# Attention over pairs of tokens instead of groups of eight, expert slots found tile by tile, and an expert pass that scatter-adds

**Profile.** The page is one execution under the profiler, slowest core; times in us unless marked ns, Lnnn a source line. Parts: engine busy times, 40 slices in busy tenths (PEclk is TensorE's granted clock), DMA queues, the critical chain, the costliest instruction groups (busy, mean ns, idle before and its releaser), DMA issues.

```text
span 2000.3 us, 40508 instructions; the slowest of 8 cores (1920.4 to 2000.3 us)
## 1 busy us (share of the span) xinstructions
PE 1477.2 (74%) x12266; PEld 934.1 (47%) x12266; DVE 973.0 (49%) x1992; ACT 1110.2 (55%) x3048; POOL 656.4 (33%) x571
## 2 busy tenths in 40 slices
PE   0468877878778787788877888887746577777777
PEld 0355554555555555555555555555522233333333
DVE  0345565555555565655556556555567322222222
ACT  0377776777676777777677777767831111111111
POOL 4133232323223222232322323322310345445454
PEclk9967888778788877888888778888867689888889
DMA  9474877768677767563333333332215965566664
GB/s 147 79 134 111 165 146 188 142 168 167 156 170 181 179 157 182 131 151 116 108 92 87 93 96 104 113 112 67 67 49 200 321 204 197 189 201 216 199 207 152
DMA packets 311995, 297.02 MB, mean 148 GB/s; under 512 B 233790, under 2 KB 234814, under 8 KB 311280
## 3 DMA queue, kind: packets, MB, share of 16 engines
q1 hardware_dynamic: 262928, 187.93, 35.8%
q0 software_dynamic: 38176, 106.46, 20.9%
q10 hardware_dynamic: 10688, 0.04, 0.5%
HBM read 171.35 MB, written 137.95 MB: 155 GB/s over the span
## 4 chain that ended last, share of the span: by engine, by line
PE 38%; ACT 21%; DMA 12%; issue 11%; DVE 10%; ACTq 3%; another core or an unknown queue 3%; SPq 2%; DVEq 0%; POOL 0%; POOLq 0%
ACT Kx L705 13%; PE DB L450 10%; PE DB L505 9%; PE DB L638 6%; ACT P L713 6%; DMA WeT<-WXS 5%; PE SB L638 3%; ACTq L655 3%; PE TB L439 2%; DMA Qx<-Qx 2%; DVE X L788 2%; PE SB L519 2%; SPq L333 2%; PE AVB L638 1%
## 5 line engine op out<-in xcount | busy, mean ns | idle before, releaser
L251 POOL TENSOR_TENSOR P<-P,R 128x512 bf16<-128x512 bf16 x256 | 278.8, 1089 | 831.1 <-DVE R L826 831.1
L713 ACT ACTIVATE P<-SB,NM 128x128 bf16<-128x128 f32 x1024 | 363.7, 371 | 221.0 <-DVE NM L821 219.0
L505 PE MATMUL DB<-WoutS,OST 128*128 128x512 bf16 x1024 | 323.0, 473 | 27.4 <-ACT Kx L705 27.4
L705 ACT ACTIVATE Kx<-DB,bk 128x256 bf16<-128x256 f32 x256 | 309.7, 1605 | 1.0 <-PE DB L484 1.0
L450 PE MATMUL DB<-xnT,WqS 128*128 128x256 bf16 x2048 | 249.5, 276 | 0.0
L826 DVE RECIPROCAL R<-SU 128x4 f32<-128x4 f32 x256 | 45.4, 177 | 409.2 <-ACT P L713 409.1
L484 PE MATMUL DB<-latT,WupK 128*128 128x256 bf16 x512 | 98.2, 342 | 175.3 <-ACT Kx L705 108.2
L245 POOL TENSOR_TENSOR LO<-XN,HI 128x1024 bf16<-128x1024 f32 x64 | 137.4, 2146 | 240.4 <-ACT HI L672 240.3
L713 ACT ACTIVATION_READ_ACCUMULATOR P<-SB,NM 128x1 f32 x1024 | 213.0, 208 | 0.0
L450 PEld LDWEIGHTS DB<-xnT,WqS 128*128 128x128 bf16 x2048 | 198.3, 99 | 23.3
L638 PE MATMUL DB<-WeS,GTr 128*128 x576 | 157.7, 429 | 42.7 <-issue 25.7
(11 more groups left out here) (133 smaller groups left out, 2491.8 us busy)
## 6 DMA issues: line engine op xcount, KB each, us to landing
X<-x SPq DMA_DIRECT2D x32, 1024.0 KB, 7.3
out<-X SPq DMA_DIRECT2D x64, 512.0 KB, 3.9
xh<-HI SPq DMA_DIRECT2D x64, 256.0 KB, 2.4
vrow<-VST SPq DMA_DIRECT2D x64, 256.0 KB, 3.4
WeB<-ew POOLq DMA_DIRECT2D x8, 2048.0 KB, 20.3
V<-vrow SPq DMA_DIRECT2D x64, 256.0 KB, 3.2
WeT<-WXS SPq DMA_DIRECT2D x64, 256.0 KB, 4.6
WeS<-WeT SPq DMA_DIRECT2D x64, 256.0 KB, 6.8
```

Source lines behind the costliest of these rows:

```text
L251: g.tensor_tensor(p3, p3, r3, ALU.mult).then_inc(s_scl, 1)
L505: last = t.matmul(db[:, :], OST[i % 2][:, c*TT+h*128:c*TT+(h+1)*128], WoutS[:, c*D+half*512:c*D+half*512+512], start=(c == 0), stop=(c == 7))
L705: last = a.activation(Kx[i % 2][:, 0:2048].rearrange("p (x c) -> p x c", c=8)[:, :, c], DB[u % 3][:, (c % 2)*TT:(c % 2)*TT+TT], AF.Identit ...
L713: last = a.activation(Pb[n % 3][:, gg*128:(gg+1)*128], SB[n % 2][:, gg*128:(gg+1)*128], AF.Exp, bias=NM[:, c:c+1], accum_out=SU[:, c:c+1])
```

**Old kernel.**

| | us |
|---|---|
| time, median of 3 runs (1993.18 to 2007.9) | 1993.7 |
| span of the profiled execution, slowest core (others from 1920.4) | 2000.3 |
| first tiles' pipeline filling, 0 to 120: TensorE busy | 37.6 |
| last output-projection matmul of the first pass ends at | 1522.4 |
| first matmul of the second pass begins at | 1577.4 |

**Task.**

```python
# x: 65536 tokens x 1024, f32 (16 x 4096)
xn = layernorm(x)
q  = xn @ Wq + bq;  lat = xn @ Wdown + bdown;  k, v = split(lat @ Wup + bup)   # 16 heads of 64
att = softmax(einsum('bthd,btgd->bthg', q, k) / 8)    # a token's 16 heads against its own 16 heads
attn = einsum('bthg,btgd->bthd', att, v) @ Wout + bout
chosen = argmax(xn @ gate_w.T)                        # one of 8 experts for each token
out = x + attn + xn + expert_w[chosen] @ xn
```

**Patch.**

- Scores: a group is now a pair of 4-token sets. Q is laid out block-diagonally in a zeroed buffer (QB), K densely (KX), so that one matmul with 128 contraction rows gives 128 x 64 scores with no mask rows; SB holds 1024 columns for 16 groups. ScalarE copies from each 32 partitions the own-token columns alone (`compact`), into 128 x 256; maximum, subtraction, exponential, sum and scaling work on these. VectorE transposes 32x32 blocks, and GpSimd spreads the result over 8 tokens with a mask multiply (`expand`) for the product with V.
- Q and K are evacuated to staging tiles with contiguous runs and put in place by four transfers each. V is computed from a copy of the latent in another column order.
- ScalarE's `hi` reads x directly, and the residual sum x*(1+rstd)+bout moves from one VectorE operation to ScalarE (`xsum`) and GpSimd (`xbias`).
- Each tile's expert choice, running counts and slots are found in the first pass (`route`), and the token numbers are scattered to a table in DRAM; after the last tile one gather and two matmuls give the lists.
- The weights' transposes and stores in the first pass are gone; SyncE's queue transposes from the bf16 copy in DRAM straight into the resident tiles after the first pass.
- The second pass no longer gathers rows of `out`: the block's product is scattered with an accumulating DMA. At most three of these are under way.
- Four PSUM banks for projections in place of three, and a new order of units within a tile.

```diff
-        def scale(n):
-            g.wait_ge(s_rd, n + 1)
-            p3 = Pb[n % 3][:, :].rearrange("p (g x) -> p g x", g=4)
-            r3 = R4[:, (n % 4)*4:(n % 4)*4+4].unsqueeze(2).broadcast_to([128, 4, 128])
...
+        def xbias(i, h):
+            g.wait_ge(s_xs, 2*i + h + 1)
+            if i == 0 and h == 0:
+                g.wait_ge(s_brow, 48)
+            xs = X[i % XR][:, h*D:(h+1)*D]
+            g.tensor_tensor(xs, xs, boB[:, :], ALU.add).then_inc(s_xb, 1)
+
+        def expand(q):
+            n, j = q//2, q % 2
+            if j == 0:
+                g.wait_ge(s_ptc, n + 1)
+            if q >= 2:
+                g.wait_ge(s_av, q - 1)
+            p3 = PTc[n % 2][:, 128*j:128*j+128].rearrange("p (s h) -> p s h", h=16).unsqueeze(2).broadcast_to([128, 8, 8, 16])
+            m3 = M8[:, :].unsqueeze(1).unsqueeze(3).broadcast_to([128, 8, 8, 16])
+            g.tensor_tensor(XE[q % 2][:, :].rearrange("p (s t h) -> p s t h", s=8, t=8), p3, m3, ALU.mult).then_inc(s_xe, 1)
+
+        def lat_order(i):
+            u = U["lat", i]
+            g.wait_ge(s_df[u % NBK], u//NBK + 1)
+            if i:
+                g.wait_ge(s_dense, U["V3", i-1] + 1)
+            g.tensor_copy(latP[:, :].rearrange("p (s g t) -> p s g t", s=4, g=16),
+                          latT[:, :].rearrange("p (s t g) -> p s g t", s=4, g=16)).then_inc(s_lat, 1)
+
+        def slot_scatter(i):
+            g.wait_ge(s_di, i + 1)
+            if i == 0:
+                g.wait_ge(s_nit, 16)
+            for h in range(2):
+                g.indirect_dma_start(out=T_d, out_offset=bass.IndirectOffsetOnAxis(ap=DI[:, 2*i+h:2*i+h+1], axis=0),
+                                     in_=TOK[:, 2*i+h:2*i+h+1], in_offset=None,
+                                     bounds_check=slot_bound, oob_is_err=False).then_inc(s_tsc, 16)
+
+        def table_gather():
+            g.wait_ge(s_tsc, 32*NT)
+            g.wait_ge(s_ri, 1)
+            g.indirect_dma_start(out=G32[:, :], out_offset=None, in_=T_d.rearrange("(r l) o -> r (l o)", l=128),
+                                 in_offset=bass.IndirectOffsetOnAxis(ap=RI[:, 0:1], axis=0),
+                                 bounds_check=row_bound, oob_is_err=False).then_inc(s_g32, 16)
 
         lo(0, 0)
         lo(0, 1)
+        xbias(0, 0)
+        xbias(0, 1)
...
             gather_hi(j)
-        for i in range(NT):
-            if i >= NT - XR:
-                g.wait_ge(s_o1[i % XR], 32*(i//XR + 1))
-        for j in range(2):
-            gather_rows(j)
+        g.wait_ge(s_ids, 1)
+        for r in range(XR):
+            last = max(i for i in range(NT) if i % XR == r)
+            g.wait_ge(s_o1[r], 32*(last//XR + 1))
         for j in range(NB):
             if j + 3 < NB:
                 gather_hi(j + 3)
-            if j + 2 < NB:
-                gather_rows(j + 2)
-            g.wait_ge(s_badd, 2*(j+1))
...
-        def transpose_we(m):
-            e, c, r = m//8, m % 8, m % 4
-            if m % 8 == 0:
-                sy.wait_ge(s_web[e], 16)
-            if m >= 4:
-                sy.wait_ge(s_wst[r], 16*(m//4))
-            sy.dma_start(WXS[r][:, :], WeB_d[e][:, c*128:(c+1)*128], transpose=True).then_inc(s_wx[r], 16)
-
-        def store_we(m):
-            e, c, r = m//8, m % 8, m % 4
-            sy.wait_ge(s_wx[r], 16*(m//4 + 1))
-            sy.dma_start(WeT_d[e, c], WXS[r][:, :]).then_inc(s_wst[r], 16)
+        def store_v(i, h):
...
+        def exchange_k(i):
+            for j in range(4):
+                u = U["K" + str(j), i]
+                sy.wait_ge(s_df[u % NBK], u//NBK + 1)
+            if i >= 2:
+                sy.wait_ge(s_smm, 2*(i-1))
+            for par in range(2):
+                src = KS[par*64:par*64+64, :].rearrange("p (b u x) -> p b u x", b=2, u=4)
+                for b in range(2):
+                    dst = KX[i % 2][b*64:b*64+64, :].rearrange("p (u o x) -> p u o x", u=4, o=2)
+                    sy.dma_start(dst[:, :, par], src[:, b]).then_inc(s_kx, 16)
+
+        def exchange_q(i):
+            for j in range(4):
+                u = U["Q" + str(j), i]
+                sy.wait_ge(s_df[u % NBK], u//NBK + 1)
+            if i < 2:
+                sy.wait_ge(s_qz, 1)
+            if i >= 2:
+                sy.wait_ge(s_smm, 2*(i-1))
+            for par in range(2):
+                src = QS[par*64:par*64+64, :].rearrange("p (b u x) -> p b u x", b=2, u=4)
+                for b in range(2):
+                    dst = QB[i % 2][b*64:b*64+64, :].rearrange("p (u b o x) -> p u b o x", u=4, b=2, o=2)
+                    sy.dma_start(dst[:, :, b, par], src[:, b]).then_inc(s_qx, 16)
...
+                exchange_k(k)
+                exchange_q(k)
+                store_v(k, 0)
+        sy.wait_ge(s_dense, U["W3", NT-1] + 1)
+        sy.wait_ge(s_av, NSUB)
         for r in range(XR):
             last = max(i for i in range(NT) if i % XR == r)
             sy.wait_ge(s_o1[r], 32*(last//XR + 1))
         for e in range(8):
+            sy.wait_ge(s_web[e], 16)
             for kc in range(8):
-                sy.dma_start(WeS[kc][:, e], WeT_d[e, kc]).then_inc(s_we[e], 16)
...
+        def rank_unit(i):
+            db = bank(U["rank", i])
+            t.wait_ge(s_run, i + 1)
+            t.matmul(db[:, 0:16], Ltri[:, :], OH[i % 2][:, :], start=True, stop=False)
+            t.matmul(db[:, 0:16], ones[:, :], RUN[i % 2][:, :], start=False, stop=True).then_inc(s_dense, 1)
+
         def k_unit(i, j):
...
         def scores(n):
-            i, q = n//8, n % 8
-            if q == 0:
-                t.wait_ge(s_qmk, 16*(i+1))
-                t.wait_ge(s_kmk, 16*(i+1))
-                if i == 0:
-                    t.wait_ge(s_mkst, 96)
-            if n >= 2:
-                t.wait_ge(s_exp, n - 1)
-            for gg in range(4):
-                last = t.matmul(SB[n % 2][:, gg*128:(gg+1)*128], q_cols(i % 2, q*4 + gg), k_cols(i % 2, q*4 + gg),
-                                start=True, stop=True)
+            i, m = n//2, n % 2
+            if m == 0:
+                t.wait_ge(s_qx, 64*(i+1))
+                t.wait_ge(s_kx, 64*(i+1))
+            if n:
+                t.wait_ge(s_cmp, n)
+            for gl in range(8):
+                for o in range(2):
+                    grp = 16*o + 8*m + gl
+                    last = t.matmul(SB[:, (2*gl+o)*64:(2*gl+o+1)*64], q_cols(i % 2, grp), k_cols(i % 2, grp),
+                                    start=True, stop=True)
             last.then_inc(s_smm, 1)
 
-        def p_transposes(n):
...
-
-        def av(n):
-            i, q = n//8, n % 8
-            t.wait_ge(s_ptev, n + 1)
-            if q % 4 == 0:
-                t.wait_ge(s_v8[q//4], 16*(i+1))
-            if n:
-                t.wait_ge(s_avev, n)
-            for gg in range(4):
-                v8 = V8[i % 2][:, (q*4+gg)*64:(q*4+gg+1)*64]
-                t.matmul(AVB[0:64, gg*64:(gg+1)*64], v8, PT[n % 2][:, gg*128:gg*128+64], start=True, stop=True)
-                last = t.matmul(AVB[64:128, gg*64:(gg+1)*64], v8, PT[n % 2][:, gg*128+64:gg*128+128],
-                                start=True, stop=True)
...
+        def av(q):
+            i, m = q//4, q % 4
+            t.wait_ge(s_xe, q + 1)
+            if m == 0:
+                for h in range(2):
+                    t.wait_ge(s_v8[h], 16*(i+1))
+            if q:
+                t.wait_ge(s_avev, q)
+            av4 = AVB.rearrange("p (b t g x) -> p b g t x", b=2, t=8, g=4)
+            for gl in range(4):
+                for b in range(2):
+                    v8 = V8[i % 2][:, b*1024+(4*m+gl)*64:b*1024+(4*m+gl+1)*64]
+                    xe = XE[q % 2][:, (gl*2+b)*128:(gl*2+b+1)*128].rearrange("p (t o c) -> p o t c", t=8, o=2)
+                    for par in range(2):
+                        last = t.matmul(av4[par*64:par*64+64, b, gl], v8, xe[:, par], start=True, stop=True)
             last.then_inc(s_av, 1)
...
+            p, a, w, nx = k < NT, k - 1, k - 2, k + 1 < NT
+            att, ww = 0 <= a < NT, 0 <= w < NT
+            if p:
+                lat_unit(k)
+                q_unit(k, 0)
+            if att:
+                scores(2*a)
+            if ww:
+                w_unit(w, 0)
+            if p:
+                k_unit(k, 0)
+                q_unit(k, 1)
+                k_unit(k, 1)
+                gate_unit(k)
+            if ww:
+                w_unit(w, 1)
+            if p:
+                k_unit(k, 2)
+            if nx:
+                transposes(k + 1, 0)
+            if p:
+                q_unit(k, 2)
+                k_unit(k, 3)
+            if att:
+                scores(2*a + 1)
+                av(4*a)
+            if p:
+                q_unit(k, 3)
+            if nx:
+                transposes(k + 1, 1)
+            if att:
+                av(4*a + 1)
+            if p:
+                rank_unit(k)
+                v_unit(k, 0)
+            if ww:
+                w_unit(w, 2)
+            if p:
+                v_unit(k, 1)
```

(328 more changed lines are left out.)

694 lines of the change are left out of this document (285 added, 409 removed).

**Predicted.** TensorE was taken to stay the bound at 32 us a tile. First pass 1135 us, transposes between the passes 110 us and second pass 334 us summed to about 1580 us, range 1450 to 1740.

**Effect.** Slower: a run takes 3.6% more time than it did.

The changed kernel takes 2075.96 us (median of 4 runs, 2070.29 to 2081.87) where the kernel before, run beside it, takes 2000.8 us. The ratio is 1.0355, 95% interval 1.0286 to 1.0425: 3.6% slower. The forecast was 1580 us.

What follows compares the result with a forecast made beforehand.

Steps and rivals of the forecast that it cites:

- GpSimd's 21 us a tile: First pass: four expansions of 1024 columns at twice 1.09 us, plus LO, bias adds and two scatters, about 21 us.
- TensorE stays the bound; I take 32 us a tile: First pass: TensorE sets a tile at 32 us against 44, 385 us less, ending near 1135 instead of 1522.
- TensorE 28 to 33 us: First pass, per tile: without P transposes, half the score columns and ScalarE's waits, TensorE takes 28 to 33 us.
- ScalarE 20: First pass, per tile: with cheaper K evacuations, fewer exponentials and the new xsum, ScalarE falls to about 20 us from 33.
- nearer full: First pass: without ScalarE's waits TensorE's granted clock, 0.82 before, should be nearer full.
- VectorE's term: First pass: VectorE stays near 25 us a tile, 26 before.
- ScalarE's relief: First pass: eight K evacuations at 0.44 us save 6 us a tile; exponentials become copies and 2 exponentials, about 4.5 us.
- 110 us for the weights' transposes: Between the passes: 64 transposes take at least 81 us at 1.27 us each; at some 1.7 us each, 110 us.
- 334 us for the rest: Second pass: without the gather of `out`, 63 blocks at 5.3 us, against 6.0 before, take 334 us.
- The one rival that was named, at 2207 us: Whole kernel: tile stays 44 us, transposes 307 us, second pass 378 us, total 2207 us; chance of slower 0.03.

Runs made afterwards that it cites:

- the kernel with all three edits: Changed kernel with V loads ahead of the x load, PSUM copy with neighbouring elements innermost, slot scatters behind the last tile: 1855.5 us, ratio 0.9344 to the kernel before.

**Why the prediction was wrong.**

The forecast was 1580 us; 2076 us were measured.

**Main cause: the scatters of slots, small writes to words close together in DRAM.** The change writes each tile's 256 token numbers, 4 bytes each, to a table in which tokens of one expert stand side by side. The forecast counted them only in GpSimd's 21 us a tile, and that was right (20.1 us, 1.0 us for the issue of each). What it put at nothing is what they do to the DMA engines that all other transfers share. Added alone to the kernel before, to neighbouring words, they made it 10.0% slower (interval 8.8 to 11.3%); with the words 64 bytes apart, 1.5% slower (0.5 to 2.5%). Taken out of the tiles of the changed kernel and issued behind the last one, they shortened a tile from 51.1 to 42.9 us between 600 and 1200 us, brought the last tile forward by 155 us or more on every core, and took the DMA share there from 0.75 to 0.49. The whole measured loss of the first pass was 74 to 117 us on the last tile's start, core by core (on another chip). The changed kernel was not tried with its words apart: there the 128 words of a scatter fall into one run of neighbouring words for each expert, and that it is their nearness that costs there too is carried over from the kernel before, not shown. By the Trainium skill (DMA: Bandwidth & Descriptors, "Issuing engines are not separate DMA queues") transfers of GpSimd's and SyncE's queues run on the same engines; the trace agrees, as a row store issued by SyncE 2.6 us behind the second scatter held the next transfer of its queue back for 16 us. By the Trainium skill (DMA: Bandwidth & Descriptors, "Specifications") transfers under 512 bytes become read-modify-writes; no trace here shows that step. If it takes place, it alone is cheap here, as writes just as small cost 1.5% with the words apart; it is neighbouring words that cost. What the memory does with neighbouring words beyond that was not looked into.

**The step that failed is "TensorE stays the bound; I take 32 us a tile": a tile took 49 us, and no engine was the bound.** Each engine's load was forecast rather well: TensorE 28 to 33 us (33.3), ScalarE 20 (16.5), GpSimd 21 (20.1); only VectorE, "near 25", was 33.0. None of them set the tile. What set it was a loop that runs through SyncE's queue, which takes its transfers in program order and stops at each wait: exchange of Q and K (the transfers that put them in place), store of V rows, store of result rows, then a load of x that waits for that very store (402 us in all, where the kernel before waited 32), and only behind it the loads of V. The product with V waits for them, the last part of Q stands behind that product in TensorE's order, and the next exchange behind Q. Between 600 and 1200 us the store of rows and the load of V make up 27% and 20% of the chain of work that ended last. The late landings behind the scatters stretch this loop; putting the V loads ahead of the x load, alone, only moved the wait to the store of V rows (52 to 257 us). With the scatters out of the tiles a tile still took 42.9 us; with the V loads ahead and the fast copy as well it took 36.4.

**TensorE's clock was not nearer full.** The forecast had it rise once ScalarE's waits were gone; it was 0.81 between 600 and 1200 us, for 0.82 before. TensorE had other waits instead: 172 us in all for loads of V and 192 us for the copy of the product with V out of PSUM.

**VectorE's term missed by the copy of the product with V out of PSUM.** The forecast said "VectorE stays near 25". In the kernel before this copy took 0.42 us for 256 columns, eight times a tile, 3.4 us. In the changed kernel it steps 512 bytes for every element it writes and takes 2.41 us, four times a tile, 9.6 us; with four neighbouring elements innermost the same copy takes 0.68 us, and VectorE is busy 27.6 us a tile. In the loop this was worth as much as the queue's order: each change alone left the ratio to the kernel before at 1.034, both brought it to 0.991, 4.3% for either of them made second.

**What was right.** ScalarE's relief came as forecast: evacuations of K with contiguous runs take 0.47 us (0.44 forecast, 1.2 to 1.6 before), and ScalarE's busy time falls from 1110 to 609 us. With the V loads ahead of the x load, the fast copy and the scatters behind the last tile, a tile takes 36.4 us at a clock of 0.92, against 32 forecast, and the kernel is 6.6% faster than before (interval 4.7 to 8.5%), although the scatters then stand alone between the passes for some 150 us. So less work and a better clock, which the forecast counted on, can be had, and were lost to the scatters and to two waits in one loop. What holds the tile above 32 us then stays open; three small VectorE operations on 16 columns, of 1.2 to 1.9 us on average, make up 10% of the chain of work that ended last there.

**Behind the first pass** the forecast was close: 110 us for the weights' transposes and 334 us for the rest, 444 us; measured from the end of the first pass at 1616 us, the last transpose is issued at 1758 and the end is at 2080, 464 us. Before, it was 478 us from 1522 to 2000. The transposes took 2.2 us each (142 us by 64) where 1.7 was taken. This stretch is no cause of the loss; it is 14 us shorter.

**The range.** 1450 to 1740 us was built from engines' busy times. The one rival that was named, at 2207 us, had the sign but the wrong parts: a tile of 44 us through exchanges and small steps (49 measured), and transposes one at a time for 307 us (142 measured). That its total lies nearer to the measured one is two misses that cancel in part; and with half of the exchange's bytes left out the wait for stored rows stayed (433 us).

**What to carry to other kernels.**

A new transfer has to be priced by what it does to the transfers behind it, not by its issue: many tiny writes to neighbouring words of DRAM cost the shared DMA engines far more than their bytes. Spacing the words removed most of the cost (10.0% to 1.5%); moving them out of the loop freed the loop, but then they took some 150 us by themselves. When a change takes load off the busiest engines, follow the in-order queues before calling one engine the bound: for each wait in a queue ask what stands behind it, and whether that closes a loop with the next tile. Give copies out of PSUM a run of neighbouring destination elements innermost (2.41 against 0.68 us here).

**What the runs showed of the hardware.**

- With 64 scatters of 128 4-byte words issued one behind another, the 16 DMA engines are shown as busy at 6 GB/s for 100 us; beside such scatters, in the kernel with all three edits, a 512 KB store took 68.6 us to land, where 3.9 us was the median in the kernel before.
- A VectorE operation on 2 or 16 columns can take 2 us. In the changed kernel's timeline (start, us, engine, line):

```profile
1340.60 2.14 POOL L261 TENSOR_TENSOR LO<-XN,HI 128x1024 bf16<-128x1024 f32 x1
...
1340.78 2.00 DVE L972 TENSOR_TENSOR sB<-sB,iotaE 128x16 f32<-128x16 f32 x1
```

It ends at 1342.78, when GpSimd's operation ends (1342.74). The same line took 174 ns at the least; it and two like it hold VectorE 130 us in all:

```profile
L972 DVE TENSOR_TENSOR sB<-sB,iotaE 128x16 f32<-128x16 f32 x32 | 47.4, 1481 | 3.3
L970 DVE TENSOR_TENSOR sB<-sA,m 128x16 f32<-128x16 f32 x32 | 43.2, 1350 | 3.5 <-DVE m L968 0.3
L991 DVE SCALAR_TENSOR_TENSOR rk<-e,rk 128x2 f32<-128x2 f32 x32 | 39.3, 1229 | 3.3
```

The Trainium skill (SBUF — State Buffer, "SBUF: two separate sides") has VectorE and GpSimd share a port pair that one of them holds for a whole instruction when VectorE reads two SBUF inputs and GpSimd reads SBUF too; the trace agrees for these lines. The other two end with GpSimd's operation of line 278 where they were compared: at 1340.67 and 1340.64 us, and at 1356.00 and 1355.98. What they cost the kernel was not tested by a run; in the kernel with all three edits lines 966, 970 and 972 make up 10% of the chain of work that ended last from 600 to 1200 us.
- The same change cost 3.6% on one chip and 9.2% on another, each beside the kernel before. Why was not looked into.
